# A group's first contraction waits for the sums two groups back, and the gathers run in a loop on staged indices

### What is the reference?

```python
def dcn(x, off_w, off_b, w):          # layers 1 and 3
    om = conv3x3(x, off_w) + off_b    # 27 channels: dy, dx, mask for 9 taps
    dy, dx, mask = split(om)
    py, px = base_y + ky + dy, base_x + kx + dx
    # bilinear: 4 corners of every pixel and tap
    s = sum(weight_c(py, px) * x[:, yc, xc] for the 4 corners c)
    return einsum('bckhw,ock->bohw', s * sigmoid(mask), w)   # k: 9 taps
```

### What does the change do?

The count `def_done`, which stands for sums that VectorE has added, starts at 4 instead of 2. TensorE's wait in `contract` (line 805) is left as it is, so it is met one group earlier; the other waits for `def_done` are raised by 2 and mean what they did. POOL's gathers, before written out group by group, run in a loop over pairs of groups. Since the index column of a gather is a fixed address in that loop, POOL copies a group's 36 columns of indices ahead into one of two buffers `IDXS` and waits for its own copy. ScalarE likewise copies a group's 4 x 36 columns of weights into one of two buffers `WS`, and ScalarE and VectorE take their scalars from there. The count `corners` starts at 18, so that the wait of the first gathers on a slot has a positive value.

```diff
...
+        IDXS = sb("IDXS", [QP, 2, GT * TAPS], I32)
+        WS = sb("WS", [QP, 2, 4, GT * TAPS])
...
-            return b * (2 * CORNERS) + which * CORNERS
+            return b * (2 * CORNERS) + (which * CORNERS + RING * STEPS)
...
-                    sp.wait_ge(def_done, b * (2 * NG * CH) + g * CH + NG * CH + 2 * CH)
+                    sp.wait_ge(def_done, b * (2 * NG * CH) + g * CH + NG * CH + 3 * CH)
...
             def gather(b, which):
 
                 at = stage_at(b, which)
-                pool.wait_ge(pos_dve, b * (2 * N_CALL * N_POS) + which * N_CALL * N_POS + N_IDX)
+                pos = b * (2 * N_CALL * N_POS) + which * N_CALL * N_POS
+
+                def stage_indices(g, odd):
+
+                    pool.tensor_copy(IDXS[:, odd], IDX[:, bass.ds(g * (GT * TAPS), GT * TAPS)]).then_inc(idx_staged, 1)
+
+                def group(g, odd, more=True):
+                    pool.wait_ge(idx_staged, b * (2 * NFULL) + g + (which * NFULL + 1))
+                    settle(pool)
+                    for k in range(TAPS):
+                        r = k % RING
+                        for t in range(GT):
+                            half = t // HALF
+                            if t % HALF == 0:
+
+                                pool.wait_ge(corners, at + g * (TAPS * STEPS) + ((k - RING) * STEPS + STEPS - 1 + half))
+                                settle(pool)
+                            pool.indirect_dma_start(
+                                out=QUAD[r][t], out_offset=None, in_=quads,
+                                in_offset=bass.IndirectOffsetOnAxis(
+                                    ap=IDXS[:, odd, t * TAPS + k:t * TAPS + k + 1], axis=0),
+                            ).then_inc(quad_in[r][half], 16)
+                        if k == 5 and more:
+                            pool.wait_ge(pos_dve, pos + ((N_CALL - 1) * N_POS + N_IDX))
+                            settle(pool)
+                            stage_indices(g + 1, 1 - odd)
+
+                pool.wait_ge(pos_dve, pos + N_IDX)
+                settle(pool)
+                stage_indices(0, 0)
                 pool.wait_ge(scratch_done, b * (2 * N_SCR) + (which + 1) * N_SCR)
                 settle(pool)
-                for g in range(NG):
-                    for k in range(TAPS):
-                        tap, r = g * TAPS + k, k % RING
-                        for t in range(GT if g < NFULL else 1):
-                            T, half = g * GT + t, t // HALF
-                            n = QP if g < NFULL else REST
-                            if t % HALF == 0 and tap >= RING:
-
-                                if tap - RING < NFULL * TAPS:
-                                    pool.wait_ge(corners, at + (tap - RING) * STEPS + (STEPS - 1 + half))
-                                else:
-                                    pool.wait_ge(corners, at + NFULL * TAPS * STEPS + (k - RING + 1) * 3)
-                                settle(pool)
-                            for call, (first, _) in enumerate(CALLS):
-                                if k == 0 and first > 0 and g * GT + t == max(first, g * GT):
-                                    pool.wait_ge(pos_dve, b * (2 * N_CALL * N_POS)
-                                                 + (which * N_CALL + call) * N_POS + N_IDX)
-                                    settle(pool)
-                            pool.indirect_dma_start(
-                                out=QUAD[r][t][0:n], out_offset=None, in_=quads,
-                                in_offset=bass.IndirectOffsetOnAxis(
-                                    ap=IDX[0:n, T * TAPS + k:T * TAPS + k + 1], axis=0),
-                            ).then_inc(quad_in[r][half], 16)
+                with pool.Fori(0, NFULL // 2 - 1) as i:
+                    group(i * 2, 0)
+                    group(i * 2 + 1, 1)
+                group(NFULL - 2, 0)
+                group(NFULL - 1, 1, more=False)
+                for k in range(TAPS):
+                    if k < RING:
+                        pool.wait_ge(corners, at + (NFULL * TAPS - RING + k) * STEPS + (STEPS - 1))
+                    else:
+                        pool.wait_ge(corners, at + NFULL * TAPS * STEPS + (k - RING + 1) * 3)
+                    settle(pool)
+                    T = NQ - 1
+                    pool.indirect_dma_start(
+                        out=QUAD[k % RING][0][0:REST], out_offset=None, in_=quads,
+                        in_offset=bass.IndirectOffsetOnAxis(
+                            ap=IDX[0:REST, T * TAPS + k:T * TAPS + k + 1], axis=0),
+                    ).then_inc(quad_in[k % RING][0], 16)
 
...
-                def scale0(g, k):
-
+                def stage_weights(g, odd):
+
+                    act.wait_ge(pos_dve, b * (2 * N_CALL * N_POS)
+                                + (which * N_CALL + (N_CALL if odd is not None else 1)) * N_POS)
+                    odd = odd or 0
+                    act.activation(WS[:, odd], W4[:, :, bass.ds(g * (GT * TAPS), GT * TAPS)], ACT.Copy)\
+                       .then_inc(w_staged, 1)
+
+                def scale0(g, k, odd):
+
+                    if k == 0:
+                        act.wait_ge(w_staged, b * (2 * NFULL) + g + (which * NFULL + 1))
+                        settle(act)
                     for half in range(2):
                         act.wait_ge(quad_in[k % RING][half], b * (2 * N_QUAD[half]) + which * N_QUAD[half]
                                     + g * (TAPS // RING * HALF * 16) + (k // RING + 1) * (HALF * 16))
                         for t in range(half * HALF, (half + 1) * HALF):
                             last = act.activation(SAMP[k % RING][t], QUAD[k % RING][t][:, 0:C], ACT.Copy,
-                                                  scale=W4[:, 0, bass.ds(g * (GT * TAPS) + (t * TAPS + k), 1)])
+                                                  scale=WS[:, odd, 0, t * TAPS + k:t * TAPS + k + 1])
                         last.then_inc(corner0, 1)
 
...
                 def group(g, odd, more=True):
                     for k in range(TAPS):
                         if k + 2 < TAPS:
-                            scale0(g, k + 2)
+                            scale0(g, k + 2, odd)
                         elif more:
-                            scale0(g + 1, k + 2 - TAPS)
+                            scale0(g + 1, k + 2 - TAPS, 1 - odd)
                         else:
                             scale0_rest(k + 2 - TAPS)
                         evacuate(g, k, odd)
-
-                scale0(0, 0)
-                scale0(0, 1)
+                        if k == 4 and more:
+                            stage_weights(g + 1, 1 - odd)
+
+                stage_weights(0, None)
+                scale0(0, 0, 0)
+                scale0(0, 1, 0)
                 with act.Fori(0, NFULL // 2 - 1) as i:
                     group(i * 2, 0)
                     group(i * 2 + 1, 1)
...
             dve.wait_ge(cleared, 5)
-            dve.sem_inc(def_done, CH)
+            dve.sem_inc(def_done, 2 * CH)
+            dve.sem_inc(corners, RING * STEPS)
             dve.sem_inc(dprod_ready, DRING)
...
-                def add_corners(g, k):
+                def add_corners(g, k, odd):
                     done = at + g * (TAPS * STEPS) + k * STEPS
+                    if k == 0:
+                        dve.wait_ge(w_staged, b * (2 * NFULL) + g + (which * NFULL + 1))
+                        settle(dve)
                     for n in range(STEPS):
...
                             last = dve.scalar_tensor_tensor(
                                 out=SAMP[k % RING][t], in0=QUAD[k % RING][t][:, (c + 1) * C:(c + 2) * C],
-                                scalar=W4[:, c + 1, bass.ds(g * (GT * TAPS) + (t * TAPS + k), 1)],
+                                scalar=WS[:, odd, c + 1, t * TAPS + k:t * TAPS + k + 1],
                                 in1=SAMP[k % RING][t], op0=ALU.mult, op1=ALU.add)
...
                 def next_stats(g, h):
 
                     if which == 0:
-                        dve.wait_ge(def_done, b * (2 * NG * CH) + g * CH + 2 * CH)
+                        dve.wait_ge(def_done, b * (2 * NG * CH) + g * CH + 3 * CH)
...
-                        add_corners(g, k)
+                        add_corners(g, k, odd)
...
-                dve.wait_ge(def_done, b * (2 * NG * CH) + (which + 1) * NG * CH + CH)
+                dve.wait_ge(def_done, b * (2 * NG * CH) + (which + 1) * NG * CH + 2 * CH)
```

More of the change, by code:

```diff
@@ L203, in build @@
         mask_ready, pos_dve = sem("mask_ready"), sem("pos_dve")
+        idx_staged, w_staged = sem("idx_staged"), sem("w_staged")
         quad_in = [[sem(f"quad_in{r}_{f}") for f in range(2)] for r in range(RING)]
```

### What did one profiled run look like?

The page is one execution under the profiler, slowest core; times in us unless marked ns, Lnnn a source line. Parts: engine busy times, 40 slices in busy tenths (PEclk is TensorE's granted clock), DMA queues, the critical chain, the costliest instruction groups (busy, mean ns, idle before and its releaser), DMA issues.

```text
span 5896.1 us, 88392 instructions
## 1 busy us (share of the span) xinstructions
PE 4691.5 (80%) x25936; PEld 3336.6 (57%) x25936; DVE 4630.6 (79%) x8201; ACT 1638.6 (28%) x3694; POOL 3740.0 (63%) x2537
## 2 busy tenths in 40 slices
PE   6987779767898777967689876897778986789767
PEld 6873348434797334934378733583348873458334
DVE  7996779677798677967689877796768977878676
ACT  1113340234111344034311134403431113430333
POOL 5875853487586675357668667535756857742676
PEclk9998889889899887989889988898889998889888
DMA  1008860688000885079700188507870028941786
GB/s 36 0 16 300 298 250 0 244 320 309 20 0 30 306 313 216 2 279 337 268 7 0 56 297 325 187 16 285 331 255 6 0 67 308 334 155 36 278 309 247
DMA packets 334309, 1038.79 MB, mean 176 GB/s; under 512 B 36442, under 2 KB 104874, under 8 KB 330925
## 3 DMA queue, kind: packets, MB, share of 16 engines
q0 software_dynamic: 254592, 924.96, 42.8%
q1 hardware_dynamic: 79404, 110.44, 5.4%
HBM read 968.08 MB, written 67.19 MB: 176 GB/s over the span
## 4 chain that ended last, share of the span: by engine, by line
DVE 26%; PE 26%; issue 23%; POOL 11%; DMA 9%; ACT 3%; DVEq 2%; POOLq 0%; SPq 0%; ACTq 0%
PE PS L846 11%; POOL ARENA L398 10%; DVE AB L1120 9%; DMA ARENA<-sampling_scratch,IDX 8%; PE PS L808 7%; DVE AB L993 7%; DVE DW L993 4%; PE PS L741 3%; DVE ARENA L993 2%; ACT AB L533 1%; PE PS L729 1%; DVE ST L907 1%; ACT XG L449 1%; PE PS L754 1%; PE PS L789 1%
## 5 line engine op out<-in xcount | busy, mean ns | idle before, releaser
L398 POOL DMA_INDIRECT ARENA<-sampling_scratch,IDX x1800 | 2308.1, 1282 | 1202.1 <-issue 469.6
L1120 DVE SCALAR_TENSOR_TENSOR AB<-ARENA,W,AB 128x256 f32<-128x256 f32 x5184 | 2096.2, 478 | 654.2 <-ACT AB L533 631.0
L808 PE MATMUL PS<-AB,DW 128*128 128x512 f32 (+1 forms) x4032 | 1881.2, 619 | 758.5 <-ACT AB L548 273.1
L808 PEld LDWEIGHTS PS<-AB,DW 128*128 128x128 f32 x4032 | 810.1, 225 | 1532.7 <-issue 874.9
L533 ACT ACTIVATE AB<-ARENA,W 128x256 f32<-128x256 f32 x1728 | 772.6, 501 | 1266.5 <-DMA ARENA<-sampling_scratch,IDX 1266.4
L548 ACT ACTIVATE AB<-PS 128x512 f32<-128x512 f32 (+1 forms) x1008 | 486.4, 532 | 568.1 <-PE PS L789 431.5
L789 PEld LDWEIGHTS PS<-SH,AB 128*128 128x128 f32 x3456 | 414.2, 143 | 343.0 <-issue 182.4
L360 POOL TENSOR_TENSOR LW<-ARENA,AB 118x1792 f32<-118x1792 f32 x112 | 364.1, 3251 | 325.2 <-ACT AB L477 187.6
L789 PE MATMUL PS<-SH,AB 128*128 128x128 f32 x3456 | 467.0, 278 | 111.1 <-DVE AB L1120 110.1
L993 DVE TENSOR_TENSOR ARENA<-ARENA,PS 118x1792 f32<-118x1792 f32 x224 | 441.2, 2008 | 1.7 <-ACT ARENA L455 1.7
L993 DVE TENSOR_TENSOR AB<-ARENA,PS 118x1792 f32<-118x1792 f32 x224 | 441.1, 2008 | 0.0
(11 more groups left out here) (106 smaller groups left out, 5041.9 us busy)
## 6 DMA issues: line engine op xcount, KB each, us to landing
sampling_scratch<-ARENA SPq DMA_DIRECT2D x88, 512.0 KB
ARENA<-sampling_scratch,IDX POOLq DMA_INDIRECT x1800, 6.1
DW<-in_dcn_wt SPq DMA_DIRECT2D x8, 2304.0 KB, 8.5
XC<-in_x SPq DMA_DIRECT2D x28, 448.0 KB, 6.4
out<-XC SPq DMA_DIRECT2D x28, 448.0 KB, 5.5
LW<-in_dyn_wt SPq DMA_DIRECT2D x4, 2304.0 KB, 8.4
sampling_scratch<-ARENA SPq DMA_DIRECT2D x16, 256.0 KB
sampling_scratch<-ARENA SPq DMA_DIRECT2D x8, 384.0 KB
```

Source lines behind the costliest of these rows:

```text
L398: pool.indirect_dma_start(out=QUAD[r][t][0:n], out_offset=None, in_=quads, in_offset=bass.IndirectOffsetOnAxis(ap=IDX[0:n, T * TAPS + k:T ...
L808: last = pe.matmul(PS[:, 4 + 2 * odd + oh, 0:n], DW[:, h, k * C + oh * P:k * C + (oh + 1) * P], SAMPT[(odd + k) % 2][h][:, 0:n], start=(k ...
L1120: last = dve.scalar_tensor_tensor(out=SAMP[k % RING][t], in0=QUAD[k % RING][t][:, (c + 1) * C:(c + 2) * C], scalar=W4[:, c + 1, bass.ds(g ...
```

### How long did it take before?

| | us |
|---|---|
| time, median of three runs (lowest to highest) | 5845.39 (5826.83 to 5858.29) |
| profiled execution, its own time | 5897.99 |
| profiled execution, span | 5896.1 |
| TensorE busy | 4691.5 |
| VectorE busy | 4630.6 |
| POOL busy | 3740.0 |
| ScalarE busy | 1638.6 |

### What was expected?

It took a chain through all engines to limit each group, with transfers as the next stop at 51.6 us. Removing 5 us in 48 groups gave 5845 - 240, about 5605 us, with the rest zero; range 5470 to 5760 us.

### Did it help?

New time over old: 0.9857, so faster.

The changed kernel takes 5761.35 us (median; 5744.2 to 5780.46), against 5848.73 us for the kernel before beside it: ratio 0.9857, 95% interval 0.9814 to 0.99. That is 87 us less; the forecast was 240 us less, and the time lies just above the stated range.

The account below looks back on a forecast made before the run.

Parts of the forecast that it names:

- the stated range: Whole kernel: predicted 5605 us, between 5470 and 5760 us; faster by over 0.5% given 0.88.
- TensorE's 485 us of waiting for sums: Sampling passes: TensorE waits at each group's first contraction for the previous group's sums, 48 waits of about 10 us.
- the step that failed: Sampling groups: DMA share rises from 0.86 to 0.94, so a group takes 55 us instead of 60, removing 240 us.
- The forecast's floor: Sampling groups: transfers stop the gain at 51.6 us a group, from 206 us of DMA work in four groups.
- all 48 waits: Sampling passes: 5 us less per group, counted over 48 groups, removes 240 us.
- the forecast's 5: Sampling groups: without TensorE's wait for sums, each group takes 5 us less, 55 us.
- its DMA share of 0.97: First group of a pass: it has no wait for sums, and its DMA engines reach a share of 0.97.
- waits that the change would end: POOL's gathers: 1.28 us each, 55.6 us a group, part of it being waits that end with the change.
- The part counted as zero: Sampling passes: register arithmetic for waits, static weight addresses and copies of indices and weights together count zero.
- The strongest way to end slower: POOL's gathers: loop registers add 0.2 us each, 62.8 us a group, about 5980 us; chance of slower 0.07.

### Why was the prediction right in direction and wrong in size?

The change is faster because TensorE's first contraction of a group no longer waits for the sums of the group before. With this alone the kernel took 5715.85 us, 2.4% less; with the loop and the copies alone 5866.34 us, a ratio of 1.0014 (0.9978 to 1.0051). The whole change takes 1.4% less. That part of the prediction held: TensorE's 485 us of waiting for sums went, and the loop by itself cost nothing.

The size failed, 87 us instead of 240, and the step that failed is the one that turned the wait into a pace: it took the DMA engines to be the next limit, busy for 0.86 of the middle of the pass, let that rise to 0.94, and got 55 us a group. The share rose to 0.91 in the first pass, but the groups behind the first went from 59.4 to 57.2 us (means over groups 1 to 5 of eight passes, from the starts of VectorE's multiply-adds). The DMA engines weren't the next limit: with half the bytes in every gather the time fell by 1.5% only, while their share of the window fell from 0.91 to 0.60. The forecast's floor, 51.6 us a group with the DMA engines busy all the time, was about the right size: when VectorE was made to pause between its multiply-adds, a group of the first pass fell to 50.8 us with the DMA engines busy for 0.99. But held gathers stopped a group before that. The sum also took all 48 waits for those of full groups: eight of them stand in the rests of 64 pixels and last 2.7 us.

What holds a group at 57 us is POOL being held up by VectorE. Some of the gathers that start beside a run of multiply-adds without a gap aren't finished until the run ends. About 19 of 216 gathers a pass took over 1.6 us, up to 10.3, before and after the change alike, and VectorE stood for the data afterwards. This was shown by making VectorE wait more: with a gap of about 0.04 us in four places of each tap's twelve multiply-adds the longest gather fell from 10.33 to 1.22 us, VectorE's wait for ScalarE from 548.5 to 35.8 us, a group to about 51 us, and the time from 5761 to 5469 us. Those 292 us exceed all that the forecast hoped to take from the wait. They don't account for the 153 us by which it missed, though, for the wait brought only about 130 us once no gather was held.

The wait itself was over-rated. With the gaps in place, putting it back cost 2.2% of the time before, about 130 us, or 3 us a group, instead of the forecast's 5. TensorE's idle time is mostly covered, since VectorE and POOL go on with the samples that lie in the ring meanwhile: over one such wait of 11.00 us VectorE was busy for 10.71 and POOL for 8.13. So the wait was worth 144 us with the gathers written out, about 90 in the loop (the whole change against the loop and the copies alone) and about 130 in the loop with the gaps, and in none of the three 240. TensorE's clock has a part in this that wasn't separated: it was granted at the lower of its two levels at the end of that wait, and the contraction behind it took 5.12 us, the next 3.60.

Two readings of the trace before gave this away. The first group of a pass had no wait for sums and took 56.8 us all the same. I took its DMA share of 0.97 from the window of 515 to 575 us, but by VectorE's multiply-adds that group ran from 492.3 to 549.0 us, and the window's last 26 us hold the next group's wait for sums, 9.96 us. Over the group itself the share was 0.81:

```profile
492.30:549.00 56.70, 37.98 (x117) 20.30 (x118) 43.44 (x109) 18.69 (x40) 42.75 (x31) 0.77 0.81 298
...
573.90 5.68 PE L808 MATMUL PS<-AB,DW 128*128 128x512 f32 x8 [9.96 <-DVE XC L1141]
```

And the gathers' mean was 1.28 us with a median of 0.94 (ns, least/median/most):

```profile
L398 POOL DMA_INDIRECT ARENA<-sampling_scratch,IDX x1800: 885/940/10327, 466.9 to 5878.2; - x180
```

I put the difference down to waits that the change would end, and it ended few of them: the mean is 1.26 us after it.

The part counted as zero held for this change: the loop, the copies and the fixed weight addresses together moved nothing by themselves. It doesn't hold in general. Once VectorE waits between its pairs, the loop and its copies are worth about 90 us (1.5%). The durations point to the fixed weight addresses, as a register instruction of 0.06 us no longer stands between a wait and the multiply-add; they weren't tried alone.

The strongest way to end slower, 0.2 us of register work on every gather, did not happen: the gathers' mean went from 1.28 to 1.26 us and the issue time from 469.6 us over 1800 gathers to 480.8 over 1728.

### What carries over to other kernels?

Before crediting a removed wait with its whole length, look for a stretch of the same kernel that runs without it (here the first group of each pass) and start the estimate from that stretch's time, after asking what else differs in it (here it has no sums to add, and holds one gather for 10.3 us). When an instruction's mean is far above its median, lay its long cases beside the other engines' timelines before putting them down to waits. Where POOL issues gathers beside a VectorE that never pauses, try a wait on VectorE: 0.04 us given away between pairs brought 5% here.

### What did the runs show of the hardware?

A gather on POOL can be held by VectorE's multiply-adds, which have two SBUF inputs, and the hold outlasts a single instruction. In the changed kernel one gather was held through a run of 24 multiply-adds, for 10.32 us, and ended 0.81 us after the last. The Trainium skill, "SBUF — State Buffer", section "Who interferes with whom", says that a DVE instruction with two SBUF inputs contends with a GpSimd instruction that reads SBUF; the gather's indices lie there. Its section "Summary: rules for kernel authors" adds that the second one to issue fully blocks until the first finishes. The trace agrees as to the block (10.32 us beside a median gather of 0.94). But it lasts while multiply-adds follow each other without a gap (start to start 0.396 us, each 0.478 us long), and not every gather beside them is held: in the eight passes of the changed kernel 110 of the 150 long gathers started within 0.02 us after a multiply-add's start, but so did 270 that weren't long. What decides between them stays open.

The hold also ends without a gap where VectorE turns to another operation. The gather at 571.73 us of the changed kernel lasted 4.05 us and ended 0.81 us after the multiply-add ahead of a sum, one of whose two inputs is in PSUM:

```profile
570.13 4.83 DVE L1164 SCALAR_TENSOR_TENSOR AB<-ARENA,WS,AB 128x256 f32<-128x256 f32 x12
574.88 0.69 DVE L1185 TENSOR_TENSOR XC<-PS,XC 128x512 f32 x1
...
571.73 4.05 POOL L397 DMA_INDIRECT ARENA<-sampling_scratch,IDXS  x1 [0.30 <-issue]
```

Of the 150 long gathers 101 ended 0.81 us after a multiply-add with a gap behind it, and 44 so after one with a sum or a batch-norm statistic behind it, which have one SBUF tensor as input. The section "Who interferes with whom" says that a DVE instruction with at most one SBUF input, outside the 2-port modes, doesn't contend with GpSimd; the trace agrees.

An engine that waited more made the kernel faster. The added gap, start to start 0.515 us instead of 0.396 us in each of four places in a tap, was cheaper than the 46 us a pass of held gathers and what they delayed.
